# SyncE's load order at the second layer's first blocks, and message gathers placed between the scatter matmuls

## The edit

SyncE loads masks and tables of blocks 0 and 1 ahead of other loads, and those of block 2 after the kept one-hots; the loads that opened a pass (`first1`) move to the end of the pass ahead (`last1`), behind the new offsets; the waits ahead of the output store now include these loads. On TensorE `edge_messages` becomes a generator that gives one gather matmul at a time. Group 1 is spread over the scatter of chunk 2 (one before it, then one after each scatter matmul); group 0 starts before chunk 3, has 4 gathers after every 5 scatter matmuls in chunks 3 and 4, and the rest comes behind chunk 4.

```diff
--- before.py
+++ after.py
@@ -539,20 +539,6 @@
                              hoh_d[bass.ds(b, 1), k, :, 0:KEPT[k] * HI].rearrange("o p n -> (o p) n")
                              ).then_inc(z.kept_in[k], 16)
 
-            def first1(r):
-                z = L[1]
-                sp.wait_ge(z.offs_in, r * 16 + 16)
-                sp.sem_inc(s_sp_waits, 1)
-                sp.wait_ge(z.mask_out, r * 144 + 144)
-                sp.sem_inc(s_sp_waits, 1)
-                for i in range(U):
-                    load_masks(i, r * NB + i, i)
-
-                sp.wait_ge(s_ytabh, (C // 2 + 1) * 16)
-                sp.wait_ge(s_ytabl, (C // 2 + 1) * 16)
-                for i in range(U):
-                    load_table(i, i)
-
             def step1(b, n, i, left):
 
 
@@ -586,18 +572,29 @@
 
             def last1(r):
 
-                sp.wait_ge(L[1].p_ready, r * GR * NJ + (GR * NJ + GR))
+                z = L[1]
+                sp.wait_ge(z.p_ready, r * GR * NJ + (GR * NJ + GR))
                 sp.sem_inc(s_sp_waits, 1)
                 move_offsets(r + 2)
+                sp.wait_ge(z.offs_in, r * 16 + 32)
+                sp.sem_inc(s_sp_waits, 1)
+                sp.wait_ge(z.mask_out, r * 144 + 288)
+                sp.sem_inc(s_sp_waits, 1)
+                for i in range(U):
+                    load_masks(i, (r + 1) * NB + i, i)
+                    load_table(i, i)
 
             for i in range(U):
                 load_raw(i, None, i)
             for i in range(2):
                 load_nodes(i, i, i)
             move_offsets(1)
-            for i in range(U):
+            for i in range(2):
                 load_edges(i, i)
-                load_raw(U + i, U + i, i)
+            load_raw(U, U, 0)
+            sp.wait_ge(L[1].mask_out, 144)
+            for i in range(2):
+                load_masks(i, i, i)
 
             for k in range(2):
                 load_kept(0, 0, k)
@@ -608,15 +605,25 @@
                 sp.wait_ge(s_yh, u + 1)
                 sp.dma_start(bass.AP(ytab_d.tensor, row * NTP * C, [[POS * C, NP], [NTP * C, rows], [1, POS * C]]),
                              ytab[:, row:row + rows, :, :].rearrange("p k n c -> p k (n c)")).then_inc(s_ytabh, 16)
+            sp.wait_ge(s_ones, U * 16)
+            sp.wait_ge(s_pats, 32)
+            sp.wait_ge(L[1].offs_in, 16)
+            sp.wait_ge(s_ready1, 1)
+
+            sp.wait_ge(s_ytabh, (C // 2 + 1) * 16)
+            sp.wait_ge(s_ytabl, (C // 2 + 1) * 16)
+            for i in range(2):
+                load_table(i, i)
             sp.wait_ge(s_yp, C // 2 + 1)
             for k in range(2, NK):
                 load_kept(0, 0, k)
-            sp.wait_ge(s_ones, U * 16)
-            sp.wait_ge(s_pats, 32)
-            sp.wait_ge(s_ready1, 1)
+            load_raw(U + 1, U + 1, 1)
+            load_edges(2, 2)
+            load_masks(2, 2, 2)
+            load_table(2, 2)
+            load_raw(U + 2, U + 2, 2)
             cnt = passes(sp, L[1])
             with sp.Fori(0, cnt) as r:
-                first1(r)
                 each_block1(r)
                 last1(r)
             for i in range(U):
@@ -632,6 +639,11 @@
                 sp.sem_inc(s_sp_waits, 1)
             sp.wait_ge(L[1].offs_in, cnt * 16 + 16)
             sp.sem_inc(s_sp_waits, 1)
+            for i in range(U):
+                sp.wait_ge(L[1].mask_in[i], cnt * (NJ * 16) + 16)
+                sp.sem_inc(s_sp_waits, 1)
+                sp.wait_ge(L[1].win_in[i], cnt * (NJ * 32) + 32)
+                sp.sem_inc(s_sp_waits, 1)
             sp.wait_ge(s_y, 1)
             sp.dma_start(out[0:96 * S, :].rearrange("(p s) c -> p s c", s=S), y[0:96, :, :]).then_inc(s_out, 16)
             sp.dma_start(out[96 * S:97 * S, :].rearrange("(p s) c -> p s c", s=S), y[96:97, :, :]).then_inc(s_out, 16)
@@ -1333,9 +1345,15 @@
                 for value, t in zip(values, tiles):
                     ins = nc.tensor.matmul(pmsg[:, place(t) * ZP * C:(place(t) + 1) * ZP * C], est[0:NR, i, t * P:t * P + PF],
                                            window[:, bass.ds(value, ZP * C)], start=True, stop=True)
-                ins.then_inc(z.p_ready, 1)
-
-            def scatter(z, n, q, k):
+                    if t == tiles[-1]:
+                        ins.then_inc(z.p_ready, 1)
+                    yield
+
+            def all_of(messages):
+                for _ in messages:
+                    pass
+
+            def scatter(z, n, q, k, between=None, every=1):
                 pe.wait_ge(z.v_ready, chunk_done(q))
                 pe.wait_ge(z.hoh_act, chunk_done(q))
                 if z.l:
@@ -1344,6 +1362,9 @@
                     for g in range(2):
                         ins = nc.tensor.matmul(acc, vst[:, k, a, g, :], hoh[:, k, a, :], start=False, stop=False,
                                                skip_group_check=True)
+
+                        if between and (a * 2 + g) % 5 < every:
+                            next(between, None)
                 ins.then_inc(z.scattered, 1)
 
             def first0(r):
@@ -1359,17 +1380,24 @@
                 q = r * NB * NG
                 pe.wait_ge(L[1].offs_in, r * 16 + 16)
                 for g in range(NG):
-                    edge_messages(0, r * NB, r * NJ, 0, q + g, g)
-                edge_messages(1, r * NB + 1, r * NJ, 1, q + NG, 0)
+                    all_of(edge_messages(0, r * NB, r * NJ, 0, q + g, g))
+                all_of(edge_messages(1, r * NB + 1, r * NJ, 1, q + NG, 0))
 
             def step1(b, n, u, i, j, left):
                 q = n * NG
+                messages = None
                 for k in range(NK):
                     if k == 2 and left:
-                        edge_messages(b + 1, n + 1, (u + 1 if i == U - 1 else u), (i + 1) % U, q + NG + 1, 1)
-                    if k == 4 and left >= 2:
-                        edge_messages(b + 2, n + 2, (u + 1 if i else u), (i + 2) % U, q + 2 * NG, 0)
-                    scatter(L[1], n, n * NK + k, k)
+                        messages = edge_messages(b + 1, n + 1, (u + 1 if i == U - 1 else u), (i + 1) % U, q + NG + 1, 1)
+                        next(messages)
+                    if k == 3:
+                        messages = None
+                        if left >= 2:
+                            messages = edge_messages(b + 2, n + 2, (u + 1 if i else u), (i + 2) % U, q + 2 * NG, 0)
+                            next(messages)
+                    scatter(L[1], n, n * NK + k, k, messages, 5 if k == 2 else 4)
+                    if messages and k != 3:
+                        all_of(messages)
 
             def layer(z, first, step):
                 nc.tensor.matmul(acc, zeros[:, 0:128], zeros[:, 0:HI], start=True, stop=False, skip_group_check=True)
```

## The computation

```python
def _L1_gnn_ref(atom_features, bond_features, pair_indices, kernel, bias):
    bond_mats = (bond_features @ kernel + bias).reshape(E, d, d)
    neigh = atom_features[pair_indices[:, 1]]
    msgs = jnp.einsum('eij,ej->ei', bond_mats, neigh)
    aggregated = jax.ops.segment_sum(msgs, pair_indices[:, 0], num_segments=atom_features.shape[0])
    return aggregated
...
x = _layernorm(x + _L0_gnn_ref(x, edge_index, W_tp, weight, bias), axis=-1)
x = _layernorm(x + _L1_gnn_ref(x, edge_attr_16, edge_index_t, L1_gnn_kernel, L1_gnn_bias), axis=-1)
```

## Where the time went without the edit

| what | us |
|---|---|
| median of the runs | 822.13 |
| profiled execution, its own time | 815.37 |
| its span | 813.4 |
| TensorE matmul busy | 723.4 (89%) |
| VectorE busy | 738.5 (91%) |
| ScalarE busy | 681.8 (84%) |
| gather matmuls, line 1334, 825 of them | 85.2 |
| scatter matmuls, line 1345, 3,300 of both layers | 579.5 |

### Profiler output for the unedited kernel

How to read it: one execution, slowest core, us unless ns; L and a number is a source line. 1 busy time by engine, 2 the same in 40 slices (tenths; PEclk the granted TensorE clock), 3 DMA queues, 4 the chain that set the end, 5 groups by cost and what they waited for, 6 DMA issues and landing times.

```text
span 813.4 us, 21319 instructions
## 1 busy us (share of the span) xinstructions
PE 723.4 (89%) x5172; PEld 433.9 (53%) x5173; DVE 738.5 (91%) x1697; ACT 681.8 (84%) x1166; POOL 31.9 (4%) x55
## 2 busy tenths in 40 slices
PE   4599999999999999992529999999999999999984
PEld 4465555555555555551515565555655555565552
DVE  7999999999999999988719999999999999999995
ACT  4499999999999999970518998888988989889772
POOL 2410000000000000010300000000000000000010
PEclk9999999999999999996858999999999999999998
DMA  4666667767666666741834777667667777667757
GB/s 130 205 215 238 221 233 229 248 225 246 236 229 230 230 231 240 238 130 30 244 92 114 181 174 176 181 170 181 170 177 179 176 181 173 177 183 177 178 146 201
DMA packets 99133, 154.80 MB, mean 190 GB/s; under 512 B 21193, under 2 KB 87806, under 8 KB 99107
## 3 DMA queue, kind: packets, MB, share of 16 engines
q1 hardware_dynamic: 97026, 148.83, 62.9%
q0 software_dynamic: 1840, 5.63, 2.4%
q10 hardware_dynamic: 240, 0.04, 0.0%
HBM read 94.93 MB, written 48.64 MB: 177 GB/s over the span
## 4 chain that ended last, share of the span: by engine, by line
PE 23%; DVE 15%; DMA 7%; issue 5%; ACT 5%; SPq 3%; ACTq 1%; DVEq 0%
PE ps L1345 16%; DMA hoh<-one_hots_kept 6%; PE ps L1334 4%; DVE reg L1208 4%; DVE reg L1213 2%; DVE vst L1079 2%; DVE hoh L1073 2%; PE ps L1407 2%; ACT reg L783 2%; ACT habs L760 2%; DVE vst L1172 1%; DVE yq L1176 1%; SPq L609 1%; ACT hoh L770 1%; DVE msg L1216 1%
## 5 line engine op out<-in xcount | busy, mean ns | idle before, releaser
L1345 PE MATMUL ps<-hoh,vst 125*128 125x392 f16 x3300 | 579.5, 330 | 28.5 <-DVE vst L1079 21.4
L1345 PEld LDWEIGHTS ps<-hoh,vst 125*128 125x128 f16 x3300 | 309.6, 98 | 269.3 <-DVE vst L1079 44.5
L760 ACT ACTIVATE habs<-iota_hi,nodes 125x392 f32<-125x392 f16 x594 | 342.2, 628 | 2.6 <-DVE nodes L1061 2.3
L770 ACT ACTIVATE hoh<-habs 125x784 f16<-125x784 f32 (+1 forms) x330 | 261.5, 793 | 0.0
L1073 DVE TENSOR_SCALAR hoh<-iota_hi,nodes 125x392 f16<-125x392 f16 x726 | 194.7, 312 | 0.0
L1079 DVE TENSOR_TENSOR vst<-mpart,nodes 125x1280 f16<-125x1280 f16 x165 | 134.6, 816 | 0.0
L1079 DVE TENSOR_TENSOR vst<-gparts,nodes 125x1280 f16<-125x1280 f16 x165 | 134.3, 814 | 0.0
L1334 PE MATMUL ps<-ywin,est 59*128 x825 | 85.2, 224 | 22.9 <-issue 22.9
L1208 DVE TENSOR_TENSOR reg<-ps,reg 125x960 f32<-125x960 f32 x66 | 65.4, 990 | 33.5 <-ACT reg L783 32.4
L1334 PEld LDWEIGHTS ps<-ywin,est 59*128 59x128 f16 x825 | 62.9, 94 | 57.4 <-issue 44.3
L783 ACT COPY reg<-ps 125x960 f32<-125x960 f32 x66 | 53.3, 808 | 23.1 <-PE ps L1334 22.8
(11 more groups left out here) (181 smaller groups left out, 278.0 us busy)
## 6 DMA issues: line engine op xcount, KB each, us to landing
hoh<-one_hots_kept SPq DMA_DIRECT2D x170, 196.0 KB, 5.3
one_hots_kept<-hoh SPq DMA_DIRECT2D x165, 196.0 KB, 4.0
reg<-dst_scratch SPq DMA_DIRECT2D x35, 781.2 KB, 4.2
est<-eparts SPq DMA_DIRECT2D x108, 97.7 KB, 3.7
raw<-in_edge_dram SPq DMA_DIRECT2D x39, 195.3 KB, 6.0
nodes<-nodes_kept SPq DMA_DIRECT2D x35, 212.5 KB, 4.0
nodes_kept<-nodes SPq DMA_DIRECT2D x33, 212.5 KB, 4.5
efr<-in_edge_dram SPq DMA_DIRECT2D x35, 195.3 KB
```

The source lines that it names most:

```text
L760: ins = nc.scalar.activation(habs[:, c, a, :], iota_hi[:], ACT.Abs, bias=hi8[:, i, t:t + 1], scale=-1.0)
L770: nc.scalar.activation(hoh[:, k, first:first + m, :], habs[:, c, 0:m, :], ACT.Relu, bias=1.0, scale=-1.0).then_inc(z.hoh_act, 1)
L1345: ins = nc.tensor.matmul(acc, vst[:, k, a, g, :], hoh[:, k, a, :], start=False, stop=False, skip_group_check=True)
```

## Forecast, written ahead of the run

The prediction took the ring of ScalarE and VectorE to set the steady blocks. It summed -3.5 us at the start, -1.3 us over the blocks and +7.7 us at the end to +2.9 us, so 825 us, range 818 to 831.

## Timing with the edit

New time over old: 1.1427, so slower.

The kernel takes 938.63 us (median of 4, 937.89 to 939.97) where the kernel before took 821.31 us beside it: ratio 1.1427, 95% interval 1.1395 to 1.1459, some 117 us slower.

What follows compares the result with a forecast made beforehand.

Steps and rivals of the forecast that it cites:

- gathers hidden between scatters should cost TensorE about 1 us less per block: Second layer's steady blocks: gathers placed between scatters relieve TensorE by about 1 us per block.
- TensorE looks full, but the ring of ScalarE and VectorE sets the block: Steady blocks: ScalarE and VectorE set the period, so relieving TensorE returns at most 0.1 us per block, some 1.3 us.
- The two copies from which the period was read: Steady blocks: ScalarE's copy was said to recur after 11.15 us from block 0 to 1, without waiting for TensorE.
- 3.5 us less at the start: Second layer's start: issuing block 0's tables once the table stores have landed saves an estimated 3.5 us on the path.
- 7.7 us more at the end: Kernel's end: the output leaves 7.7 us later, near 818.5 us, behind loads for a pass that never comes.
- 6.4 us expected: Kernel's end: issuing three masks and six tables for a pass that never comes takes 6.4 us.
- 2.5 us were taken: Kernel's end: the landing of those unneeded loads adds some 2.5 us before the output leaves.
- The range of 818 to 831 us: Whole kernel: range around 825 us; chances 0.15 faster by over 0.5%, 0.45 within 0.5%, 0.40 slower by over 0.5%.

## Looking back

### Why the prediction was wrong

The main cause of the slowdown is the place of the 59-row gathers between 125-row scatters. Each such pair took TensorE 0.43 us, while with the gathers widened to 125 rows (the added rows are zeros), in the same order, it took 0.22 us and the kernel fell from 938.63 to 847.99 us. With a fixed window address and no registers the pair stayed at 0.43 us and the kernel at 935.82 us, so it isn't the dynamic address; and since the widened gathers alternate in the same way, it isn't the alternation of accumulators. What differs is the row count, and what it costs is the overlap of weight load and matmul: the gather's load began 0.27 us after the scatter's matmul in the mixed order, and together with it when the rows were equal. Each of the two changes in a pair costs about 0.1 us: from gather to scatter it took 0.16 us against 0.06 with equal rows, from scatter to gather 0.27 against 0.16. The Trainium skill, page "TensorEngine Tiling (Array Packing)", section "Key Properties", says that a change of the tiling mode drains TensorE; a 64-row mode and a full mode are among those that the page lists. The trace agrees with such a rule, with 0.43 against 0.22 us for a pair; that the 59-row matmul runs in the 64-row mode, and that a drain and not a held-back weight load takes the time, was not read from a record.

Point by point:

- The step that failed: "gathers hidden between scatters should cost TensorE about 1 us less per block". They cost 3.6 us more (110.8 us over 31 block steps). The step took the gather's 0.10 us as time that a scatter could hide, and never asked whether two matmuls of different row counts overlap. Before, they met only at the four borders of two whole groups in a block; the change made it up to 50. With equal rows the step would have held: the widened gathers took 9.7 us off TensorE's 99.5 busy us in the 100 us from 602 us on, some 1.1 us for each 11.25 us block.
- "TensorE looks full, but the ring of ScalarE and VectorE sets the block": right of the kernel before, and shown by the widened gathers. They cut TensorE's busy time from 99.5 to 89.8 us in these 100 us, yet first to last copy took 372.0 us against 369.3 before. But a floor set by one ring holds only while TensorE stays under it. In the changed kernel TensorE is busy for 100.0 us of these 100, and VectorE for 72.3 us. The two copies from which the period was read, at 431.02 and 442.17 us, are those of blocks 1 and 2 and not 0 and 1 (block 0's starts at 421.19 us); the period of 11.15 us stays.
- "3.5 us less at the start", as the tables are issued ahead of other loads: mis-sized. With SyncE's new load order and TensorE's order as before, the first gather came 12.97 us after VectorE's offset work (406.62 to 419.59), before 13.07 us (405.93 to 419.00): a gain of 0.1 us. In the whole change it was 12.04 us, a gain of 1.0 us. The chain of waits of the changed kernel has the landing of the table's own stores ahead of the table loads, 7.28 us from 399.83 us on: taking masks and one-hots out of the way moved the issue only as far as that landing. Before, their issue had filled the same time. From the issue of the last table store to that of the first table load it took 6.5 us before (404.78 to 411.28), 6.2 us in the whole change (402.00 to 408.23) and 7.2 us with the load order alone (403.69 to 410.89).
- "7.7 us more at the end", as the output store waits for loads of a pass that never comes: right in kind, too small. It was 13.0 us with the load order alone and 14.8 us in the whole change. The issue was sized well (6.4 us expected, 918.84 to 925.34 us measured, 6.5 us); the landing took 7.5 us (925.34 to 932.86) where 2.5 us were taken, a term with no row behind it. The kernel before had a nearer one: its first table load took 5.3 us to land (411.67 to 416.97 us in its chain of waits).
- The range of 818 to 831 us would have held the new load order alone, at 827.28 us, but partly by luck: its start gained 3.4 us less than forecast and its end cost 5.3 us more, while the kernel before took 818.93 us beside it and not the 822.13 us from which the forecast started. For the gathers the range had only a small gain or none; that the matmuls could follow each other more slowly was no case in it.

What stays open: what inside TensorE takes the 0.1 us at a change of the row count; why the loads at the end took 7.5 us to land; and with the widened gathers the stretch of copies is 2.7 us longer than before, and which of their remaining waits makes this was not separated.

### What to carry to other kernels

Before matmuls are interleaved, compare their row counts: here a 59-row matmul hid behind a 125-row one only after it was widened to 125 rows, and the distance from a matmul to the next weight load in the trace tells. Other pairs of row counts were not measured. Work moved for an engine that isn't the bound has little to win, so look at the ring that sets the period first: with TensorE relieved by 9.7 us in 100, the copies still took 372.0 us against 369.3. And a prefetch for the next turn of a loop with a count from the data is paid in full after the last turn when the program waits for it before its result goes out, here with 13.0 to 14.8 us.

### What the hardware showed that was not expected

TensorE's clock: with the second layer's scatters cut to the 59 rows of the gathers (one run, 1074.47 us) the granted clock was 0.50 in every stretch from 420 to 1,030 us, the 1.2 GHz level, though TensorE was busy for all of 602 to 702 us. In the other runs, after a similar idle stretch (around 400 to 418 us, and 420 to 438 us with the widened gathers), it was 0.99 to 1.00 in the stretches from 452 to 802 us. What kept it at the lower level was not found.

VectorE behind GpSimd's fills: in the run with the widened gathers, the timeline between the layers shows

```profile
357.04 7.90 POOL L717 MEMSET est<- 32x9375 f16 x1
...
358.86 6.11 DVE L1008 TENSOR_SCALAR offw<-lowb,pstate,base 33x25 f32<-33x25 f32 x1
...
365.00 7.91 POOL L719 MEMSET est<- 64x9375 f16 x1
365.01 7.93 DVE L1010 TENSOR_SCALAR offw<-offw 33x25 f32<-33x25 f32 x1
```

The two VectorE operations took 0.29 and 0.17 us in the kernel before; here each ends just when a fill does (364.97 and 364.94, 372.94 and 372.91 us). That is 13.6 us of the 19.0 us by which the first gather of the second layer came later. The Trainium skill, page "SBUF — State Buffer", section "SBUF: two separate sides", says that VectorE and GpSimd share one port pair under an exclusive lock that is held for a whole instruction; this trace agrees, with 6.11 us for an operation of 0.29 us. Not every VectorE operation is held up: eight on single columns ran in 0.15 to 0.21 us each while the first fill was under way (357.14 to 358.82 us).
